# Sums of the masked scores taken by ScalarE from the score pair's own PSUM banks, instead of from a second set of TensorE matmuls

**Profile.** How to read it: one execution, slowest core, us unless ns; L and a number is a source line. 1 busy time by engine, 2 the same in 40 slices (tenths; PEclk the granted TensorE clock), 3 DMA queues, 4 the chain that set the end, 5 groups by cost and what they waited for, 6 DMA issues and landing times.

```text
span 1495.5 us, 28704 instructions
## 1 busy us (share of the span) xinstructions
PE 1389.6 (93%) x9774; PEld 829.9 (55%) x9775; DVE 902.5 (60%) x1710; ACT 806.5 (54%) x1757; POOL 624.6 (42%) x749
## 2 busy tenths in 40 slices
PE   6888999999999999999999987999999999999990
PEld 3444333333333333333333334999999999999980
DVE  4587888888888898889988978741111111111115
ACT  4554777778788888888788885311111111111114
POOL 3234444544455544544455522333333333333325
PEclk9999999999999999999999998999999999999995
DMA  3665732112220223113232233666666666666647
GB/s 124 161 160 133 254 43 43 24 21 43 43 43 7 38 43 43 27 17 43 43 45 56 80 120 121 173 175 184 187 183 176 179 180 180 188 184 175 178 113 228
DMA packets 100406, 166.85 MB, mean 112 GB/s; under 512 B 12400, under 2 KB 67568, under 8 KB 100304
## 3 DMA queue, kind: packets, MB, share of 16 engines
q1 hardware_dynamic: 86672, 146.87, 36.8%
q0 software_dynamic: 13632, 18.69, 7.8%
HBM read 130.76 MB, written 34.77 MB: 111 GB/s over the span
## 4 chain that ended last, share of the span: by engine, by line
PE 73%; DVE 16%; issue 5%; POOL 2%; ACT 2%; DMA 2%; SPq 0%; POOLq 0%; DVEq 0%; ACTq 0%
PE ps L1277 17%; PE ps L1293 16%; PE ps L1177 12%; PE ps L1335 11%; DVE negmax L1793 9%; PE ps L1149 9%; PE ps L1142 2%; PE ps L1105 2%; DVE wfc L1767 1%; POOL wfc L878 1%; PE ps L1266 1%; POOL x L740 1%; DMA arena<-qk_parts 1%; ACT yx L893 1%; PE ps L1114 1%
## 5 line engine op out<-in xcount | busy, mean ns | idle before, releaser
L1793 DVE TENSOR_REDUCE negmax<-ps 128x1 f32<-128x1024 f32 x512 | 605.5, 1216 | 112.8 <-PE ps L1335 112.6
L986 ACT ACTIVATE wfc<-ps 128x512 f32<-128x512 f32 x768 | 430.3, 597 | 136.5 <-PE ps L1149 130.1
L1038 ACT ACTIVATE wfc<-ps 128x512 f32<-128x512 f32 x142 | 84.8, 597 | 423.5 <-PE ps L1277 423.5
L1277 PEld LDWEIGHTS ps<-yx,wfc 128*128 128x128 f32 x2272 | 265.8, 193 | 3.9 <-issue 0.6
L1277 PE MATMUL ps<-yx,wfc 128*128 128x128 f32 x2272 | 267.1, 276 | 0.0
L1293 PE MATMUL ps<-arena,wfc 128*128 x1136 | 257.2, 379 | 0.1
L800 POOL TENSOR_TENSOR wfc<-wfc,causal 128x512 f32<-128x512 f32 x128 | 162.4, 1269 | 227.2 <-issue 97.9
L866 POOL DMA_INDIRECT expert_out<-wfc,rt x71 | 112.8, 1589 | 299.9 <-DVE wfc L1729 289.3
L1293 PEld LDWEIGHTS ps<-arena,wfc 128*128 128x128 f32 x1136 | 210.4, 190 | 26.2 <-issue 0.6
L1335 PE MATMUL ps<-arena 96*128 96x512 bf16 x704 | 212.2, 383 | 12.6 <-DVE negmax L1793 9.1
L1149 PE MATMUL ps<-arena 120*128 120x512 bf16 x528 | 193.1, 386 | 2.7 <-ACT wfc L986 1.6
(11 more groups left out here) (212 smaller groups left out, 1270.7 us busy)
## 6 DMA issues: line engine op xcount, KB each, us to landing
wfc<-in_L_ffn_w_fc SPq DMA_DIRECT2D x71, 1024.0 KB, 5.3
arena<-qk_parts SPq DMA_DIRECT2D x132, 128.0 KB, 5.5
qk_parts<-x SPq DMA_DIRECT2D x32, 384.0 KB, 2.8
arena<-in_L_ffn_w_proj SPq DMA_DIRECT2D x8, 1024.0 KB, 8.3
wfc<-qk_parts SPq DMA_DIRECT2D x60, 128.0 KB, 5.1
expert_out<-rt SPq DMA_DIRECT2D x3, 1408.0 KB, 11.3
yx<-in_L_attn_content SPq DMA_DIRECT2D x8, 512.0 KB, 4.3
x<-in_L_attn_content SPq DMA_DIRECT2D x1, 4096.0 KB, 15.4
```

Of the source, the lines that this page charges most:

```text
L986: nc.scalar.activation(et_sb[b % NET][:, hl, :], bank, ACT.Exp).then_inc(s_expB, 1)
L1038: nc.scalar.activation(hidT[s][:, 4 * hf:4 * hf + 4, :], bk(1 + hf).rearrange("p (c t) -> p c t", c=4), ACT.Gelu).then_inc(s_ge, 1)
L1277: ins = nc.tensor.matmul(bk(1 + hf)[:, c * P:(c + 1) * P], w1[s][:, kc * FF + (4 * hf + c) * P:kc * FF + (4 * hf + c + 1) * P], xsT[:, kc, :],
L1793: nc.vector.tensor_reduce(negmax[:, hl % 2, i:i + 1], ps[:, 2 * (k % 2):2 * (k % 2) + 2, :], AX.XY, ALU.max, negate=True).then_inc(s_max, 1)
```

**Old kernel.**

| what | value |
|---|---|
| time, median of 3 runs | 1498.85 us (1496.71 to 1498.89) |
| span of the profiled execution | 1495.5 us |
| PE busy | 1389.6 us, 93% |
| DVE busy | 902.5 us, 60% |
| ACT busy | 806.5 us, 54% |
| POOL busy | 624.6 us, 42% |

**Computes.**

```python
scores = jnp.einsum('bqhd,bkhd->bhqk', Q, K) / math.sqrt(HEAD_DIM)
alpha = jax.nn.softmax(scores, axis=-1)          # over all keys
causal = jnp.tril(jnp.ones((n, n), dtype=bool))
alpha = jnp.where(causal, alpha, 0)              # masked after the softmax
Y = jnp.einsum('bhqk,bkhd->bqhd', alpha, V).reshape(b, n, d)
```

**Patch.**

1. The 16 corner chunks of each group are gone from TensorE. After VectorE has the maximum of a score pair of the first half of the queries, ScalarE exponentiates that pair's banks in place, with the negated maximum as its bias, from key (i+1)*128 to 1024, and sums along the row.
2. With that, the blocks of the first half beyond the diagonal need no chunk columns: chunks, their exponentials and the products by ones start at query i*128.
3. Banks 0 to 6 are given to pairs, chunks, transposes and maxima from one list worked out ahead; a pair takes two neighbouring banks. Within a head the query tiles go 3, 4, 2, 5, 1, 6, 0, 7.
4. In a unit, TensorE issues its products by V last; ScalarE takes the chunks first, then the maxima, then the corner of the unit before.
5. In the projections the last three reciprocal roots move from ScalarE and VectorE to GpSimd.

```diff
-        NCH = (NBU + HQ) * GH
+        NCH = NBU * GH
+        NCO = HQ * GH
+        ROWS = (3, 4, 2, 5, 1, 6, 0, 7)
+        LAG_C = 1
...
-            out = [("n", 0, up)] if up else []
+            out = [("n", first_query(b), up)] if up else []
...
+        KEPT = {"turn": 2.75, "chunk": 1.5, "maxima": 1.0, "pair": 2.0, "corner": 3.0}
...
+                if kind == "pair":
+                    corner = is_corner(what[2])
+                    two = [(b, b + 1) for b in range(6 if x < LOW_ENDS else 3)]
+                    mine = min(two, key=lambda t: (max(until[t[0]], until[t[1]]), until[t[0]] + until[t[1]]))
+                    kept = KEPT["corner" if corner else "pair"]
+                else:
+                    free = range(7) if x < LOW_ENDS else range(4, 7)
+                    mine = (6,) if what == ("turn", NGR - 1, 1) else (min(free, key=lambda b: until[b]),)
+                    kept = KEPT[kind]
...
# ScalarE, unit k
-                        if is_corner(c):
-                            hl, i = divmod(c // 4, HQ)
-                            if c < 4:
-                                wait_pos(act, s_dt, g - 2)
-                            nc.scalar.activation(bank, bank, ACT.Exp,
-                                                 accum_out=den_u[:, (u - back) % NSL, hl, i:i + 1]).then_inc(s_expB, 1)
-                            continue
...
-                        nc.scalar.activation(et_sb[b % NET][:, hl, :], bank, ACT.Exp).then_inc(s_expB, 1)
+                        nc.scalar.activation(et_sb[b % NET][:, hl, q0:512], bank[:, q0:512], ACT.Exp).then_inc(s_expB, 1)
...
+                    for x, back in due(at_corner, k):
...
+                        act.wait_ge(s_max, U * g + x + 1)
+                        part = ps[:, b:b + 2, :].rearrange("p b n -> p (b n)")[:, (i + 1) * P:N]
+                        nc.scalar.activation(part, part, ACT.Exp, bias=negmax[:, hl % 2, i:i + 1],
+                                             accum_out=den_u[:, (u - back) % NSL, hl, i:i + 1]).then_inc(s_crn, 1)
...
# TensorE
-                if is_corner(c):
-                    hl, i = divmod(c // 4, HQ)
-                    nc.tensor.matmul(bk(ring_bank("chunk", g, c)), qs[v][0:MROW + MR, hl, i * P:(i + 1) * P],
-                                     ks[v][0:MROW + MR, hl, 512:1024], start=True, stop=True).then_inc(s_ST, 1)
-                    return
...
+                elif is_corner(x):
+                    pe.wait_ge(s_crn, NCO * g + corners(x) + 1)
...
+            def pair(p, u, k):
+                hl, i = k // QT, ROWS[k % QT]
...
+                for hf in range(2):
+                    if x >= PRO:
+                        ring_free("pair", p, k, hf)
...
+                    ins = nc.tensor.matmul(bk(pair_bank(p, k) + hf), qs[u][0:SROWS, hl, i * P:(i + 1) * P],
+                                           ks[u][0:SROWS, hl, hf * 512:(hf + 1) * 512], start=True, stop=True)
+                ins.then_inc(s_S, 1)
```

More of the change, by code:

```diff
@@ L252, in sandwich @@
         s_expB = sem("s_expB")
+        s_crn = sem("s_crn")
+        s_rsc = sem("s_rsc")
         s_mask = sem("s_mask")
@@ L366, in upper, with first_query, is_corner, corners @@
             return min(max((i + 1) * P - hf * 512, 0), 512)
+        def first_query(b):
+            i, hf = BURSTS[b]
+            return 0 if hf else i * P
         NDG = sum(diagonal(b) for b in range(NBU))
-        BURST_IN_8 = (4, 7, 9)
-        at_chunk = [U + LAG_B + U * c // NCH for c in range(NCH)]
+        BURST_IN_8 = (4, 8, 10)
+        at_chunk = [U + LAG_B + (U * c + NBU) // NCH for c in range(NCH)]
         def chunk_of(b, hl):
[L374 to L379, removed]
+            return GH * b + hl
+        def is_corner(k):
+            return ROWS[k % QT] < HQ
+        def corners(k):
+            return sum(is_corner(x) for x in range(k))
         at_mask = [at_chunk[chunk_of(b, GH - 1)] for b in range(NBU)]
@@ L401, in sandwich @@
         at_ex = [QT * hl + LAG_E for hl in range(GH)]
+        at_corner = [x + LAG_C for x in range(U)]
         AT_VH = U - 2
@@ L406, in due @@
             return [(n, x // U) for n, x in enumerate(at) if x % U == k]
-        assert U * 2 == NCH
         def live(p, back):
@@ L486, in sandwich @@
         UNIT0, PER = 3, 8
+        ON_ACT = UNIT0 + 2
         PRO = PER * (NC - UNIT0)
@@ L516, in ring_entries @@
                 p, k = divmod(x, U)
-                out += [("turn", p - back, j) for j, back in due(at_turn, k) if live(p, back)]
-                chunks = [("chunk", p - back, c) for c, back in due(at_chunk, k) if live(p, back)]
+                chunks = [(x, ("chunk", p - back, c)) for c, back in due(at_chunk, k) if live(p, back)]
                 out += chunks[:1]
-                out += [("maxima", p - back, hl) for hl, back in due(at_m, k) if live(p, back)]
+                out += [(x, ("turn", p - back, j)) for j, back in due(at_turn, k) if live(p, back)]
@@ L521, in ring_entries @@
                 out += chunks[1:]
+                out += [(x, ("pair", p, k))] if live(p, 0) else []
+                out += [(x, ("maxima", p - back, hl)) for hl, back in due(at_m, k) if live(p, back)]
             return out
         RING = ring_entries()
-        HOLD = 4
+        KEPT = {"turn": 2.75, "chunk": 1.5, "maxima": 1.0, "pair": 2.0, "corner": 3.0}
+        LOW_ENDS = NGR * U - QT
         def ring_banks():
             bank, user = {}, {}
[L530 to L539, removed]
@@ L541, in sandwich @@
-        RING_BANK, RING_USER = ring_banks()
+            last = {0: ("pair", 1, PRO - U - 2), 1: ("pair", 1, PRO - U - 2),
+                    2: ("pair", 1, PRO - U - 1), 3: ("pair", 1, PRO - U - 1), 4: None, 5: None, 6: None}
+            until = {0: PRO, 1: PRO, 2: PRO + 1, 3: PRO + 1, 4: PRO, 5: PRO, 6: PRO}
+            for x, what in RING:
+                kind = what[0]
+                if kind == "pair":
[7 more added lines that the diff above has]
+                    kept = KEPT[kind]
+                bank[what], user[what] = mine[0], [last[b] for b in mine]
+                for b in mine:
+                    last[b], until[b] = what, x + kept
@@ new lines, in ring_banks, with pair_bank @@
+            return bank, user
+        RING_BANK, RING_USER = ring_banks()
+        LOW_CHUNK = max((NCH * x[1] + x[2] + 1 for x, b in RING_BANK.items() if x[0] == "chunk" and b < 4), default=0)
+        LOW_MAXIMA = max((GH * x[1] + x[2] + 1 for x, b in RING_BANK.items() if x[0] == "maxima" and b < 4), default=0)
+        LOW_TURN = max((2 * x[1] + x[2] + 1 for x, b in RING_BANK.items() if x[0] == "turn" and b < 4), default=0)
+        def pair_bank(p, k):
+            return 2 * (k % 2) if U * p + k < PRO else RING_BANK["pair", p, k]
@@ L549, in turn_bank @@
             return 7 if g == 0 else ring_bank("maxima", g, hl)
-        assert PRO > U + max(at_m) - U and ring_bank("turn", NGR - 1, 1) == 6
+        assert PRO > U + max(at_m) - U and ring_bank("turn", NGR - 1, 1) == 6 and PRO % 2 == 0
         @block.sync
@@ L840, in gather, with root_c @@
                     .then_inc(s_xs[t % 2], 16)
+            def root_c(n):
+                pool.wait_ge(s_var, n + 1)
+                pool.tensor_tensor(rstd[:, n % 2, :], mv[:, n % 2, :, 1], mhalf[:, :], ALU.pow).then_inc(s_rsc, 1)
             for c in range(NC):
                 for pos in range(PER):
+                    if pos == 7 and ON_ACT <= c + 2 < NC:
+                        root_c(c + 2)
                     if pos == 0 and c:
@@ L962, in body @@
                         exp_gate(i)
+                    for c, back in due(at_chunk, k):
+                        if not live(p, back):
+                            continue
+                        g = p - back
+                        bank = bk(ring_bank("chunk", g, c))
+                        act.wait_ge(s_ST, NCH * g + c + 1)
+                        b, hl = divmod(c, GH)
+                        q0 = first_query(b)
+                        wait_pos(act, s_pv, NBU * g + b - NET + 1)
+                        nc.scalar.activation(et_sb[b % NET][:, hl, q0:512], bank[:, q0:512], ACT.Exp).then_inc(s_expB, 1)
                     for hl, back in due(at_m, k):
@@ L970, in body @@
                                        bk(turn_bank(hl, p - back))[MROW:MROW + MR, 0:P]).then_inc(s_mtc, 1)
-                    for c, back in due(at_chunk, k):
-                        if not live(p, back):
+                    for x, back in due(at_corner, k):
+                        if not live(p, back) or not is_corner(x):
                             continue
-                        g = p - back
-                        bank = bk(ring_bank("chunk", g, c))
-                        act.wait_ge(s_ST, NCH * g + c + 1)
-                        if is_corner(c):
-                            hl, i = divmod(c // 4, HQ)
-                            if c < 4:
-                                wait_pos(act, s_dt, g - 2)
```

(102 more changed lines are left out.)

**Estimate beforehand.** TensorE was taken to bound attention before, VectorE and ScalarE near 1.25 us per unit after. 0.085 us on 465 units gave 40 us, the drain about 4: 1499 - 44 = 1455 us, 1430 to 1482 in 8 of 10 cases.

**Outcome.** The edit saved 0.78% of the run time.

The changed kernel took 1485.97 us (median of 4 runs, 1485.15 to 1487.23) against 1498.37 us before; the ratio is 0.9922, with a 95% interval of 0.991 to 0.9933. It is faster by 12.4 us, where 44 us were forecast.

What follows compares the result with a forecast made beforehand.

Steps and rivals of the forecast that it cites:

- That TensorE sets the pace, and ceases to: In attention: TensorE, 97% busy at 1.47 us per unit, loses about 0.19 us and is no longer the bound.
- That VectorE keeps 1.26 to 1.30 us of work per unit, so that a unit takes 1.385 us from 200 us on: In attention: VectorE's work stays, ScalarE's stays near 1.2 us; imperfect overlap of the two puts the unit at 1.385 us.
- the 0.1 us or so that it allowed for engines that don't overlap perfectly: In attention: allowance between two engines near 1.25 us and the 1.385 us unit, for the chain from maximum to freed banks.
- a saving of 0.085 us was forecast for every unit: In attention, 200 to 880 us: 0.085 us saved on each of some 465 units, 40 us in all.
- The number of units and the stages at either end: Some 465 units between 200 and 880 us; about 4 us from the final drain; corner sums during projections may cost ScalarE a few.
- the 4 us that the end of attention, after the last score pair, was to give: End of attention: about 4 us more saved from the drain after the last pair.
- The rival, a convoy behind ScalarE's sum: In attention: banks held through maximum and sum, three engines in convoy at 1.50 us per unit, about 1513 us; slower: 0.11.

**Why the prediction was right in its direction and wrong in its size.**

Forecast were 1455 us (1430 to 1482); measured were 1485.97 us, 12.4 us faster than before instead of 44.

**That TensorE sets the pace, and ceases to.** This held. TensorE was 98% busy in groups 2 to 5 before (186.03 of 189.52 us) and is 89% busy after; its work per unit (one head and 128 queries, with one row maximum) fell by 0.21 us, from 1.45 to 1.25, where 0.19 was forecast.

**That VectorE keeps 1.26 to 1.30 us of work per unit, so that a unit takes 1.385 us from 200 us on.** This is the step that failed. The 1.30 us came from dividing VectorE's 88.5 us in one window of 100 us by the 68 maxima of the window ahead of it; at the 1.508 us per unit of that later stretch it holds only 66. The windows also straddle two mixes of work: attention runs in 16 groups of 32 units, and from group 6 on, at 375 us in the kernel before, each group carries layer-norm work. Over whole groups VectorE's work is 1.24 us per unit in groups 2 to 5 and 1.34 in groups 7 to 14 of the kernel before, and 1.37 there after the change. In groups 2 to 5 the forecast of the unit was close: 1.399 us against 1.385. That is partly luck, as the 0.1 us or so that it allowed for engines that don't overlap perfectly rested on no row; VectorE's idle time there is 0.15 us. In groups 7 to 14 the unit is 1.495 us, against 1.508 before: a saving of 0.085 us was forecast for every unit, and in the larger part of attention it was 0.013. The estimate took one unit for all of attention, and no further cost for VectorE's small instructions in their new timing.

**The main cause of the missing gain** is VectorE's layer-norm work in the later groups, and most of its cost is two instructions per group that add epsilon to 128x2 variances. They take 1.26 and 0.97 us, because each waits for the GpSimd instruction that is running: in all ten groups they end within 0.03 us of its end, and unhindered the same instruction takes 0.17 us. While TensorE set the pace, such work of VectorE was largely hidden (0.9 us of a group for all of the layer norm); now VectorE is the fullest engine, and the same work costs 2.9 us. With these two instructions alone replaced by 60 ns memsets, which started during the same GpSimd instructions and did not wait, the changed kernel took 1463.78 us, 22.2 us less. With all of the layer-norm work replaced, it took 1458.14 us, 27.8 us less, while the same replacement gave the kernel before only 10.5 us (1487.74 us). Without that work the change is thus worth 29.6 us, of which the work takes back 17. The two instructions alone were not taken out of the kernel before, so their share of the 17 us is an estimate: as all of the layer-norm work was worth 10.5 us there, at least some 12 (22.2 less 10.5).

The Trainium skill has the rule on its page "SBUF — State Buffer", in the section "Who interferes with whom": VectorE and GpSimd share one pair of SBUF ports, VectorE's `tensor_scalar` can use it, and whichever instruction starts first holds it to its end while the other blocks entirely. The trace agrees: 0.97 us for an addition that started 0.32 us into a masking of 1.27 us, and 0.17 us for three that started 0.12 us ahead of one, in the kernel with every third chunk's matmul issued twice. The same section says that `tensor_reduce` never contends on this chip, and the maxima, which read PSUM here, do stay at 1.22 us throughout.

**The number of units and the stages at either end.** Counted were 465 units between 200 and 880 us. From group 2 on there are 448, in groups 0 and 1, beside the projections, the change cost 2.1 us, and the 4 us that the end of attention, after the last score pair, was to give are not there: from the first maximum of group 15 to the end both kernels take 686.7 us. Together these are about 7 of the 32 us that are missing.

**The rival, a convoy behind ScalarE's sum.** The rival was that a corner's pair holds two banks until ScalarE has summed, so that the engines move in convoy and the kernel slows down. It did not come, but a part of its wait did: in groups 7 to 14 TensorE's idle time that ends on such a sum is 33.0 of 382.6 us. With that sum cut to 64 columns, a unit in groups 2 to 5 took 1.407 us against 1.399, so that wait isn't the limit there; groups 7 to 14 gained 5.5 us, groups 0 and 1 some 4 us, and the whole kernel fell by 10 us, to 1475.72 us. How much of that is for ScalarE's time, and how much for the banks, was not separated.

**TensorE's clock.** The granted clock fell to 0.5 for some 3.4 us six times in groups 7 to 14 of the changed kernel, and never in those groups of the kernel before. It is a small part of the missing gain: with ScalarE's sum cut short the clock fell once there, the two additions kept their 1.27 and 0.98 us, and the shorter sum and the missing falls together gave those 5.5 us, where taking out the layer-norm work gave 22.9 us in the same groups.

**What was left over, and stays open.** Of the 32 us that are missing, another 7 or so were not traced to a step. VectorE's unit has 0.13 to 0.15 us of idle time in both stretches (in groups 2 to 5, 179.02 less 160.34 us over 128 units), most of which ends on the next pair's matmuls. In groups 2 to 5, 16 matmuls more on TensorE cost some 2 us per group, and a maximum over half the columns gave 2.2 us per group; so several engines are near their limit there, and no single one was shown to be the bound. Which of the change's five parts moved the additions against GpSimd's instructions was not tested.

**What to carry to other kernels.**

When a change takes load off the engine that sets the pace, sum the next engine's work for every stretch with a different mix of work, over whole periods, and not from a round window: a stretch that carries extra work on the next engine can swallow the gain. Then look at that engine's smallest instructions by shape: a mean several times that of the same shape elsewhere can be a wait that was hidden so far and won't be any longer. Here two instructions per group, of 0.17 us each when nothing holds them up, run while GpSimd was busy, cost more than the whole change gained.

**What the hardware showed beyond that.**

The length of the wait goes by when the addition starts. The same addition of 128x2 numbers took 168, 892, 975, 1262 or 1889 ns over these kernels, with steady values in each kernel and each place. A memset of the same tile took 60 ns in the places where the additions took 1262 and 975, though GpSimd was running the same instructions.

TensorE's clock fell seven times between 401 and 788 us of the changed kernel. Two short windows around one of the falls:

```profile
569.00:572.40 3.40, 3.40 (x31) 1.55 (x30) 3.37 (x7) 2.21 (x6) 3.10 (x5) 0.50 1.01 157
566.00:569.00 3.00, 1.55 (x10) 0.75 (x10) 3.00 (x6) 2.16 (x8) 0.21 (x2) 1.00 0.16 47
```

TensorE was busy for 1.55 of the 3.0 us ahead of the fall, and then ran for 3.4 us at 0.50, that is at 1.2 GHz. Its matmuls just before another fall, at 425.65 us; the bracket tells how long it stood idle before, and what ended that:

```profile
425.31 0.73 PE L1191 MATMUL ps<-arena 120*128 120x512 bf16 x2 [1.16 <-ACT ps L1026]
```

Line 1026 is ScalarE's corner sum. Ahead of each of the seven falls TensorE's last pause, 1.00 or 1.16 us, ended on such a sum; three of the falls came before their group's two additions, four some 3.5 us after the second one. What brings the falls was not settled. In groups 7 to 14 the clock fell six times (mean 0.97); once without the layer-norm work, once without the two additions, once with the sum cut short and the additions kept, and not at all with every third chunk's matmul issued twice.

A fall cost little. Without the two additions, the group that held one took 46.65 us, and the groups three before and three after it 45.50; without the layer-norm work it was 46.23 against 45.19; with the short sum 47.48 with and without. In the changed kernel, the three of groups 7 to 14 with a fall in their last quarter took 48.4 us and the others 47.5, which would be some 3 us in all.
